# Graph layer on one core: rows of a group stored four to a partition, GpSimd's addition placed behind the neighbouring g_lo, mask sums one pair later

## Chip, cores and metric

One core of one Trainium2 chip. The metric is device time in microseconds (us) of one execution; lower is better. The engines are named as in the profile: PE (TensorE, matrix products; PEld is its weight load), DVE (VectorE), ACT (ScalarE), POOL (GpSimd) and SP (SyncE, which only issues transfers here).

## The reference, cut to what matters

`x` is 4096 x 256, `adj` a 4096 x 4096 matrix of zeros and ones; everything is float32. `adj` serves as both adjacencies.

```
h = relu(layernorm(x))
hs = h @ W_sa;  s_left = hs @ a[:256];  s_right = hs @ a[256:]
e  = where(adj != 0, exp(-leaky_relu(s_left[:, None] + s_right[None, :], 0.01)), 0)
x_a = (e / (sum(e, axis=1) + 1e-5)) @ hs
x_b = adj @ (h @ W_gcnb) + b_gcnb
gate_a = sigmoid([adj @ h, h] @ Wa.T + ba);  gate_b = sigmoid([adj @ h, h] @ Wb.T + bb)
out = x + sigmoid(gate_a * x_a + gate_b * x_b)
```

So there are two large products, `adj @ h` (called conv below) and `e @ h` (attn); the 256 x 256 weights are applied to their sums afterwards.

## The kernel before

**Tiling.** The 4096 target rows are 8 groups g of 512 (`GW`), the 4096 source nodes 32 blocks of 128. A pair p is two source blocks for one group: 16 pairs a group (`PG`), 128 in all (`NPAIR`). The adjacency comes from memory transposed, one tile `raw` (128 x 1024 float32, 512 KB) a pair, and it is loaded twice, once for conv and once for attn.

**Prologue.** `x` comes in 16 steps q of two blocks (`xin`). DVE takes statistics (L561), POOL the reciprocal deviation (`to_rstd`, L321 to L327: `veps`, `rstd`, `mr`, `nmr`), ACT writes the normalised `xn`, its float16 part `xh16` and its rounded part `x_hi`, POOL the remainder `xl16` (`rest_16`, L332), DVE the remainder `x_lo` and dot products (`junk`, L574). PE multiplies conv tiles of groups 0 and 1 meanwhile (L760, L761); tile q of group 0 needs `xl16` of step q.

**Main loop**, one turn for each pair on each engine. ACT: `to_exp` (L429, twice; `e_ps` in PSUM, two buffers) and `to_hi` of the pair before (L436, `g_hi`). DVE: `to_g` (L607, twice; `e_ps` from PSUM times the `raw` tile into `g_all`), in four turns of each group the dot products of the next group's own rows (`dots_l` once and `dots_gate` twice, `junk`, L574), then `to_lo` of the pair before (L614, `g_lo`, 128 x 1024, both inputs in SBUF). POOL: `to_esum` (L353) adds the pair's `g_all` into `esum`; after the 16th pair `etot` is the sum of its halves (L358). PE: 12 matrix products of 512 columns with `x_hi`, `x_lo`, `g_hi` and `g_lo` (L777 to L779), and in most turns one conv tile (8 products).

**What orders the work.** Each engine runs its own list, written out by the loops; semaphores tie them. `g_all`, `g_hi` and `g_lo` have three buffers, so `to_hi` and `to_lo` of pair p wait until PE is through pair p-3, and ACT and DVE run about three turns ahead of PE. `AFTER[p]` lists the conv tiles that PE takes behind pair p; `ENDS[g]` is the pair behind which conv of group g ends. Behind it come, by turn numbers counted from `ENDS[g]` or from `PG*g`: `sum_hi` on ACT and `sum_lo` on DVE (L455, L622: the PSUM sums into `s_hi` and `s_lo`), the products with the weights on PE (`rows_out`, L788; one block of 128 rows in each of four turns), and DVE's reads of them (`conv_out` L630, `mix` L662). Conv and attn share the buffers `s_hi`, `s_lo` and `post_ps`.

**The path of l.** `lcol` (the per-row left score) is a column a block in SBUF. `store_l` (L415) writes it to memory in 4-byte pieces and `load_l` (L421) reads it back as a row broadcast to all partitions (`lbc`). Both are issued from ACT's queue, and `load_l` waits for the store. In the prologue the store stands behind step q=5 and the x loads of later steps are issued from the same queue.

## Time and profile before

| | us |
|---|---|
| median of 3 runs | 732.33 |
| lowest, highest | 732.16, 732.51 |
| the profiled execution's own time | 728.91 |
| its span | 727.1 |
| PE busy in it | 665.3 |
| DVE busy in it | 579.5 |
| POOL busy in it | 441.5 |
| mean granted PE clock, as a share of full speed | 0.973 |

The span runs from the first to the last instruction. Around it lie 1.8 us of the profiled execution (728.91 less 727.1). Busy times of PE are those of its matrix products.

### The profile page before, as it was taken

What the parts mean: (1) busy time and instruction counts of PE and PEld (TensorE: products, weight loads), DVE (VectorE), ACT (ScalarE), POOL (GpSimd) and SP (SyncE); (2) the same over time, 40 slices, a digit from 0 to 9 for tenths busy, and PEclk for the clock granted to TensorE, in tenths of its full rate; (3) what the DMA queues carried; (4) which work ended last, traced back from release to release, by engine and by line L of the source; (5) the groups of instructions that cost most, each with busy time, mean ns of one, the idle gap of its engine ahead of it and who ended that gap; (6) DMA issues with size and microseconds to landing.
All of it is one profiled execution on the core that took longest, in us unless ns stands there. A gap on an engine that the chain in (4) does not pass through costs nothing.

```text
span 727.1 us, 9020 instructions
## 1 busy us (share of the span) xinstructions
PE 665.3 (92%) x3016; PEld 442.9 (61%) x3016; DVE 579.5 (80%) x926; ACT 402.3 (55%) x603; POOL 441.5 (61%) x204
## 2 busy tenths in 40 slices
PE   2759898999989998999989997899889997999996
PEld 1224376667657675667657675567566665667685
DVE  4939569878997879887997699795996799676694
ACT  4646555555554754656546546472655455555473
POOL 4637363774566654865487646694477445766782
PEclk9898999999999999999999999999999999999999
DMA  8697974496569856976588554974579755776440
GB/s 321 156 279 244 317 266 146 137 330 213 186 228 229 271 185 195 229 274 229 175 198 309 180 168 154 244 251 147 175 110 367 229 177 174 212 265 198 150 145 29
DMA packets 59550, 154.35 MB, mean 212 GB/s; under 512 B 9328, under 2 KB 25328, under 8 KB 59504
## 3 DMA queue, kind: packets, MB, share of 16 engines
q10 hardware_dynamic: 28336, 74.09, 34.3%
q1 hardware_dynamic: 31168, 79.70, 33.9%
q8 instruction: 23, 0.38, 0.2%
q14 instruction: 23, 0.19, 0.1%
HBM read 149.56 MB, written 4.21 MB: 211 GB/s over the span
## 4 chain that ended last, share of the span: by engine, by line
PE 62%; DVE 16%; issue 10%; DMA 9%; ACT 1%; POOL 1%; DVEq 0%; ACTq 0%
PE attn_ps L777 12%; PE attn_ps L779 11%; PE attn_ps L778 11%; PE conv_ps L760 10%; PE conv_ps L761 9%; PE post_ps L788 5%; DVE g_all L607 5%; DVE junk L574 5%; DVE g_lo L614 4%; DMA xin<-in_x 3%; DMA raw<-in_adjt 3%; DMA l_scratch<-lcol 2%; PE attn_ps L760 1%; PE attn_ps L761 1%; PE post_ps L814 1%
## 5 line engine op out<-in xcount | busy, mean ns | idle before, releaser
L353 POOL TENSOR_TENSOR esum<-esum,g_all 128x1024 f32<-128x1024 f32 x120 | 357.0, 2975 | 227.7 <-DVE g_all L607 223.3
L429 ACT ACTIVATE e_ps<-lbc,nr 128x512 f32<-128x512 f32 x256 | 169.5, 686 | 162.2 <-DVE g_all L607 127.6
L777 PE MATMUL attn_ps<-g_hi,x_hi 128*128 128x512 f32 x512 | 215.0, 420 | 26.2 <-DVE g_lo L614 24.6
L614 DVE TENSOR_TENSOR g_lo<-g_all,g_hi 128x1024 fp32r<-128x1024 f32 x128 | 203.6, 1590 | 12.0 <-ACT g_hi L436 11.8
L779 PE MATMUL attn_ps<-g_lo,x_hi 128*128 128x512 f32 x512 | 204.3, 399 | 0.0
L778 PE MATMUL attn_ps<-g_hi,x_lo 128*128 128x512 f32 x512 | 204.2, 399 | 0.0
L607 DVE SCALAR_TENSOR_TENSOR g_all<-e_ps,cap,raw 128x512 f32<-128x512 f32 x256 | 179.1, 741 | 25.2 <-issue 12.4
L760 PE MATMUL conv_ps<-raw,xh 128*128 128x512 bf16 x448 | 175.3, 391 | 6.0 <-DMA raw<-in_adjt 6.0
L761 PE MATMUL conv_ps<-raw,xl 128*128 128x512 bf16 x448 | 173.8, 388 | 0.0
L436 ACT ACTIVATE g_hi<-g_all 128x1024 fp32r<-128x1024 f32 x128 | 134.3, 1049 | 39.2 <-PE attn_ps L779 34.4
L777 PEld LDWEIGHTS attn_ps<-g_hi,x_hi 128*128 128x128 f32 x512 | 98.7, 193 | 54.9 <-DVE g_lo L614 29.7
L779 PEld LDWEIGHTS attn_ps<-g_lo,x_hi 128*128 128x128 f32 x512 | 98.5, 192 | 22.1
L778 PEld LDWEIGHTS attn_ps<-g_hi,x_lo 128*128 128x128 f32 x512 | 98.9, 193 | 19.1
L574 DVE CUSTOM_DVE_ANT_0 junk<-xg,gate_bc 128x256 f32<-128x256 f32 x56 | 95.7, 1744 | 0.0
L760 PEld LDWEIGHTS conv_ps<-raw,xh 128*128 128x128 f16 x448 | 43.1, 96 | 79.7 <-issue 26.7
L761 PEld LDWEIGHTS conv_ps<-raw,xl 128*128 128x128 f16 x448 | 43.6, 97 | 45.4 <-issue 0.8
L788 PE MATMUL post_ps<-w_hi,s_hi 128*128 128x258 f32 (+1 forms) x128 | 45.7, 357 | 0.6 <-DVE stage L662 0.6
L760 PE MATMUL attn_ps<-raw,xh 128*128 128x512 bf16 x64 | 28.8, 450 | 16.3 <-POOL xl L332 15.9
L788 PE MATMUL post_ps<-w_lo,s_hi 128*128 128x258 f32 (+1 forms) x128 | 36.1, 282 | 0.0
L788 PE MATMUL post_ps<-w_hi,s_lo 128*128 128x258 f32 (+1 forms) x128 | 36.1, 282 | 0.0
L630 DVE TENSOR_TENSOR stage<-post_ps,bias_bc 128x256 f32<-128x256 f32 x32 | 13.4, 420 | 23.3 <-PE post_ps L788 23.2
L561 DVE BATCH_NORM_STATS2 stats<-xin 128x6 f32<-128x256 f32 x32 | 12.0, 416 | 22.9 <-DMA xin<-in_x 22.9
(66 smaller groups left out, 457.6 us busy)
## 6 DMA issues: line engine op xcount, KB each, us to landing
raw<-in_adjt SPq DMA_DIRECT2D x128, 512.0 KB, 4.6
raw<-in_adjt ACTq DMA_DIRECT2D x128, 512.0 KB, 4.2
xres<-in_x SPq DMA_DIRECT2D x8, 512.0 KB, 13.2
xin<-in_x ACTq DMA_DIRECT2D x14, 256.0 KB, 6.9
xg<-in_x SPq DMA_DIRECT2D x7, 512.0 KB, 7.7
out<-xres SPq DMA_DIRECT2D x7, 512.0 KB, 3.5
lbc<-l_scratch ACTq DMA_DIRECT2D x8, 256.0 KB, 7.7
wraw<-in_weights ACTq DMA_DIRECT2D x1, 514.0 KB, 3.3
```

The lines of the kernel that those rows point to most:

```text
L353: pool.tensor_tensor(s, s, src, ALU.add).then_inc(esum_done, 1)
L429: act.activation(e_ps[:, n % 2, :], lbc[:, g % 2, :], ACT.Exp, bias=nr[:, j:j + 1], scale=-(1.0 - SLOPE)).then_inc(exp_done, 1)
L436: act.activation(g_hi[:, p % RH, :, :], g_all[:, p % RG, :, :], ACT.Copy).then_inc(ghi_done, 1)
L574: dve.tensor_tensor_reduce(out=junk[:, k % 2, :], in0=a, in1=w, scale=sign / XSC, scalar=0.0, op0=ALU.mult, op1=ALU.add, accum_out=to).the ...
L607: dve.scalar_tensor_tensor(out=g_all[:, p % RG, n % 2, :], in0=e_ps[:, n % 2, :], scalar=cap[:, j:j + 1], in1=raw[:, SLOT["g", p][0], n % ...
L614: dve.tensor_tensor(g_lo[:, p % RH, :, :], g_all[:, p % RG, :, :], g_hi[:, p % RH, :, :].bitcast(F32), ALU.subtract).then_inc(glo_done, 1)
L760: pe.matmul(acc[:, f, :], xh16[:, j, cols], m, start=(j == 0), stop=False)
L761: mm = pe.matmul(acc[:, f, :], xl16[:, j, cols], m, start=False, stop=(j == NB - 1))
L777: pe.matmul(attn_ps[:, f, :], x_hi[:, j, cols], hi, start=(j == 0), stop=False)
L778: pe.matmul(attn_ps[:, f, :], x_lo[:, j, cols], hi, start=False, stop=False)
L779: mm = pe.matmul(attn_ps[:, f, :], x_hi[:, j, cols], lo, start=False, stop=(j == NB - 1))
L788: mm = pe.matmul(out_cols, a[:, f, rows], w[:, f, cols], start=(i == 0), stop=(i == len(parts) - 1))
```

## The change

The work is the same. What moves:

- **Node order.** A group's 512 rows are now four to a partition (row 4p+k of the group is partition p of block k) instead of a partition's rows being 128 apart. The loads of x, the output, the host's layout of the adjacency and the sums follow. The i columns of a tile stay in natural order, so `sum_hi`, `sum_lo` and the `etot` addition read with a step of four floats (`by_block`) and write densely.
- **l in 16-byte pieces.** 128 pieces a store instead of 512. The store stands at q=7 (before 5) and turn +12 (before +11), the load at q=10 (before 9) and turn +14 (before +13).
- **POOL.** `to_esum(p)` waits in addition for `g_lo` of the pair in front; `final` stands one turn later; in the prologue `rest_16(q)` stands ahead of `to_rstd` of a later batch.
- **One turn later:** `sum_hi` and `sum_lo` of conv, `conv_out`, the gates, `shares`, `mix`, `to_tanh`. Those of attn's sums stay.
- **Conv tiles.** A group's first tile comes a turn later; the last two groups end at pairs 100 and 117 (before 101 and 119).

```diff
-    ENDS = [-2, 5, 23, 41, 58, 83, 101, 119]
+    ENDS = [-2, 5, 23, 41, 58, 83, 100, 117]
...
-        spots = [lo - (-(i + 1) * (hi - lo) // PG) for i in range(PG)]
+        spots = [lo + 1 - (-(i + 1) * (hi - lo - 1) // PG) for i in range(PG)]
...
-        xb = x.rearrange("(b p) d -> p b d", p=P)
+        xb = x.rearrange("(g p k) d -> p g k d", p=P, k=GB)
...
+        def by_block(ap):
+            return ap.rearrange("p (i k) -> p k i", k=GB)
...
                 pool.wait_ge(stt_done, 2 * p + 2)
+                if p:
+
+                    pool.wait_ge(glo_done, p)
...
-                    pool.tensor_tensor(etot[:, :], esum[:, 0, :], esum[:, 1, :], ALU.add).then_inc(merge_done, 1)
+                    pool.tensor_tensor(etot[:, :].rearrange("p (k i) -> p k i", k=GB), by_block(esum[:, 0, :]), by_block(esum[:, 1, :]),
+                                       ALU.add).then_inc(merge_done, 1)
...
             for q in range(PG):
+                rest_16(q)
                 if q % 2 == 0 and q // 2 + 2 < len(BATCH):
                     to_rstd(q // 2 + 2)
-                rest_16(q)
...
-                    if p == PG * g + PG + 9:
+                    if p == PG * g + PG + 10:
                         final(g)
...
-                    act.dma_start(l_dram[g, :, :].rearrange("b p -> p b"), lcol[:, g * GB:(g + 1) * GB]).then_inc(l_stored, 16)
+                act.dma_start(l_dram[g, :].rearrange("(p k) -> p k", k=GB), lcol[:, g * GB:(g + 1) * GB]).then_inc(l_stored, 16)
...
-                if q == 5:
+                if q == 7:
                     store_l(0)
...
-                    if p == ENDS[g] + 3:
+                    if p == max(ENDS[g] + 4, 1) - (g == 0):
                         sum_hi("conv", g)
...
-                        if p == PG * (g - 1) + 11:
+                        if p == PG * (g - 1) + 12:
                             store_l(g)
...
-                        if p == PG * (g - 1) + 13:
+                        if p == PG * (g - 1) + 14:
                             load_l(g)
...
-                        if p == ENDS[g] + 5 + ib:
+                        if p == ENDS[g] + 6 + ib:
                             conv_out(g, ib)
...
-                        if p == PG * g + PG + 4 + ib:
+                        if p == PG * g + PG + 5 + ib:
                             mix(g, ib)
```

The first place is POOL in the prologue. The names are those above; `xl` is `xl16`, `xh` is `xh16`. Before, from the batch of steps 2 and 3 on:

```order
L321 TENSOR_SCALAR veps<-mv 128x4 [waits mv_done]
L323 TENSOR_TENSOR rstd<-veps,half 128x4 [waits pow_step]
L325 TENSOR_TENSOR mr<-mv,rstd 128x4 [waits pow_step]
L327 TENSOR_SCALAR nmr<-mr 128x4 [waits pow_step]
L332 TENSOR_TENSOR xl<-xn,xh 128x512 [waits xh16_done] x2
```

And of the change:

```order
L336 TENSOR_TENSOR xl<-xn,xh 128x512 [waits xh16_done]
L325 TENSOR_SCALAR veps<-mv 128x4 [waits mv_done]
L327 TENSOR_TENSOR rstd<-veps,half 128x4 [waits pow_step]
L329 TENSOR_TENSOR mr<-mv,rstd 128x4 [waits pow_step]
L331 TENSOR_SCALAR nmr<-mr 128x4 [waits pow_step]
L336 TENSOR_TENSOR xl<-xn,xh 128x512 [waits xh16_done] x2
```

The remainder of an even step q no longer stands behind the statistics of steps q+2 and q+3.

The second place is POOL in the main loop, group 1. Before:

```order
L350 COPY esum<-g_all 128x1024 [waits merge_done,stt_done]
L353 TENSOR_TENSOR esum<-esum,g_all 128x1024 [waits esum_done,stt_done] x9
L363 TENSOR_TENSOR xres<-stage,xres 128x1024 [waits res_in,tanh_done]
L353 TENSOR_TENSOR esum<-esum,g_all 128x1024 [waits esum_done,stt_done] x6
L358 TENSOR_TENSOR etot<-esum 128x512 [waits den_mm,esum_done]
```

And of the change:

```order
L357 COPY esum<-g_all 128x1024 [waits merge_done,glo_done,stt_done]
L360 TENSOR_TENSOR esum<-esum,g_all 128x1024 [waits esum_done,glo_done,stt_done] x10
L371 TENSOR_TENSOR xres<-stage,xres 128x1024 [waits res_in,tanh_done]
L360 TENSOR_TENSOR esum<-esum,g_all 128x1024 [waits esum_done,glo_done,stt_done] x5
L365 TENSOR_TENSOR etot<-esum 128x512 [waits den_mm,esum_done]
```

Each addition has `glo_done` among its waits, and the output's addition (`xres`) stands behind one more pair.

The third place is DVE in the turns of pairs 20 to 22; the last of them is the first of group 1 with dot products (`dn`, `post_ps` and `ca` are `shares`, `stage` is `mix`). Before:

```order
L614 TENSOR_TENSOR g_lo<-g_all,g_hi 128x1024 [waits attn_done,ghi_done]
L649 TENSOR_TENSOR dn<-post_ps,ceps 128x4 [waits ceps_done,post_mm]
L652 RECIPROCAL post_ps<-dn 128x4 [waits dn_step]
L655 TENSOR_TENSOR ca<-post_ps,gate 128x4 [waits gate_done,dn_step]
L662 SCALAR_TENSOR_TENSOR stage<-post_ps,ca,stage 128x256 [waits dn_step,v_done,post_mm]
L607 SCALAR_TENSOR_TENSOR g_all<-e_ps,cap,raw 128x512 [waits ghi_done,esum_done,glo_done,adj_in3,exp_done]
L607 SCALAR_TENSOR_TENSOR g_all<-e_ps,cap,raw 128x512 [waits exp_done]
L614 TENSOR_TENSOR g_lo<-g_all,g_hi 128x1024 [waits attn_done,ghi_done]
L662 SCALAR_TENSOR_TENSOR stage<-post_ps,ca,stage 128x256 [waits v_done,post_mm]
L607 SCALAR_TENSOR_TENSOR g_all<-e_ps,cap,raw 128x512 [waits ghi_done,esum_done,glo_done,adj_in4,exp_done]
L607 SCALAR_TENSOR_TENSOR g_all<-e_ps,cap,raw 128x512 [waits exp_done]
L574 ISA junk,lcol<-xg,wl_bc 128x256 [waits own_done,xg_done]
```

And of the change, the same turns:

```order
L620 TENSOR_TENSOR g_lo<-g_all,g_hi 128x1024 [waits attn_done,ghi_done]
L613 SCALAR_TENSOR_TENSOR g_all<-e_ps,cap,raw 128x512 [waits ghi_done,esum_done,glo_done,adj_in5,exp_done]
L613 SCALAR_TENSOR_TENSOR g_all<-e_ps,cap,raw 128x512 [waits exp_done]
L620 TENSOR_TENSOR g_lo<-g_all,g_hi 128x1024 [waits attn_done,ghi_done]
L655 TENSOR_TENSOR dn<-post_ps,ceps 128x4 [waits ceps_done,post_mm]
L658 RECIPROCAL post_ps<-dn 128x4 [waits dn_step]
L661 TENSOR_TENSOR ca<-post_ps,gate 128x4 [waits gate_done,dn_step]
L668 SCALAR_TENSOR_TENSOR stage<-post_ps,ca,stage 128x256 [waits dn_step,v_done,post_mm]
L613 SCALAR_TENSOR_TENSOR g_all<-e_ps,cap,raw 128x512 [waits ghi_done,esum_done,glo_done,adj_in4,exp_done]
L613 SCALAR_TENSOR_TENSOR g_all<-e_ps,cap,raw 128x512 [waits exp_done]
L580 ISA junk,lcol<-xg,wl_bc 128x256 [waits own_done,xg_done]
```

`shares` and the first `mix` stand a turn later, and with them the reads of `post_ps`; `g_all`, the dot products and `g_lo` keep their order among themselves.

## Rows read from the trace of the kernel before

**Rows 1.** Stretches: us, busy (instructions) by engine, PE clock, DMA share, GB/s.

```profile
0.00:92.80 92.80, 64.95 (x241) 25.93 (x241) 59.84 (x184) 51.55 (x100) 48.36 (x65) 0.93 0.84 266
92.80:716.30 623.50, 596.07 (x2746) 413.15 (x2744) 514.70 (x729) 348.46 (x498) 393.13 (x140) 0.98 0.67 207
716.30:727.10 10.80, 4.28 (x33) 3.86 (x32) 5.00 (x13) 2.29 (x6) 0.00 (x0) 0.90 0.15 49
```

**Rows 2.** PE's waits from 92.8 to 716.3: us in total, times, longest.

```profile
PE attn_ps L777 <- DVE g_lo L614: 24.6, 11, 3.7
PE attn_ps L777 <- DVE s_lo L622: 1.5, 1, 1.5
PE conv_ps L760 <- DMA raw<-in_adjt: 1.2, 1, 1.2
```

**Rows 3.** Timeline of a dot-product turn and of the fourth: start, us, instruction.

```profile
184.49 1.40 DVE L607 SCALAR_TENSOR_TENSOR g_all<-e_ps,cap,raw 128x512 f32<-128x512 f32 x2
186.14 2.60 DVE L574 CUSTOM_DVE_ANT_0 junk<-xg,gate_bc 128x256 f32<-128x256 f32 x1
190.55 1.40 DVE L607 SCALAR_TENSOR_TENSOR g_all<-e_ps,cap,raw 128x512 f32<-128x512 f32 x2
...
206.51 2.58 DVE L574 CUSTOM_DVE_ANT_0 junk<-xg,gate_bc 128x256 f32<-128x256 f32 x1
...
185.97 2.50 POOL L353 TENSOR_TENSOR esum<-esum,g_all 128x1024 f32<-128x1024 f32 x1 [1.24 <-DVE g_all L607]
...
206.25 2.55 POOL L363 TENSOR_TENSOR xres<-stage,xres 128x1024 f32<-128x1024 f32 x1
...
210.49 0.50 PE L777 MATMUL attn_ps<-g_hi,x_hi 128*128 128x512 f32 x1 [2.11 <-DVE g_lo L614]
```

**Rows 4.** Tiles: durations ns min/median/max; and a timeline at 215 us.

```profile
L614 DVE TENSOR_TENSOR g_lo<-g_all,g_hi x128: 1207/1219/3400, 84.3 to 709.8; 128x1024 fp32r<-128x1024 f32 x128
...
L353 POOL TENSOR_TENSOR esum<-esum,g_all x120: 2350/3197/3469, 84.5 to 708.3; 128x1024 f32<-128x1024 f32 x120
...
215.48 9.99 POOL L353 TENSOR_TENSOR esum<-esum,g_all 128x1024 f32<-128x1024 f32 x3 [0.33 <-DVE g_all L607]
...
216.45 1.41 DVE L607 SCALAR_TENSOR_TENSOR g_all<-e_ps,cap,raw 128x512 f32<-128x512 f32 x2
```

**Rows 5.** PE timeline: a pair's products, a conv tile, the next pair.

```profile
257.15 0.39 PE L777 MATMUL attn_ps<-g_hi,x_hi 128*128 128x512 f32 x1
...
259.90 0.40 PE L760 MATMUL conv_ps<-raw,xh 128*128 128x512 bf16 x1
...
262.44 0.39 PE L777 MATMUL attn_ps<-g_hi,x_hi 128*128 128x512 f32 x1
```

**Rows 6.** Two of the 20 us stretches, columns as in the first group.

```profile
240.00:260.00 20.00, 20.00 (x96) 14.11 (x95) 15.56 (x20) 12.43 (x20) 12.26 (x5) 1.00 0.68 225
...
440.00:460.00 20.00, 17.00 (x66) 11.57 (x67) 19.96 (x25) 10.04 (x14) 13.95 (x5) 0.91 0.68 196
```

**Rows 7.** The prologue: timeline, l's transfer to landing, and one stretch.

```profile
44.81 0.75 DVE L561 BATCH_NORM_STATS2 stats<-xin 128x6 f32<-128x256 f32 x2 [9.17 <-DMA xin<-in_x]
...
50.63 0.54 POOL L321 TENSOR_SCALAR veps<-mv 128x4 f32<-128x4 f32 x1 [11.60 <-DVE mv L564]
...
54.20 0.59 PE L760 MATMUL attn_ps<-raw,xh 128*128 128x512 bf16 x1 [5.87 <-POOL xl L332]
...
l_scratch<-lcol ACTq DMA_DIRECT2D x1, 2.0 KB, 11.4
...
40.00:60.00 20.00, 12.38 (x42) 4.22 (x41) 11.92 (x39) 8.32 (x17) 6.29 (x8) 0.83 0.82 293
```

**Rows 8.** The sums' two halves and the last `etot`.

```profile
L622 DVE SCALAR_TENSOR_TENSOR s_lo<-attn_ps,s_hi 128x512 fp32r<-128x512 f32 x18 | 11.7, 688 | 9.0 <-ACT s_hi L455 9.0
...
L455 ACT ACTIVATE s_hi<-attn_ps 128x512 fp32r<-128x512 f32 x18 | 10.5, 595 | 23.0 <-PE attn_ps L779 16.1 <-PE post_ps L788 6.7
...
711.59 2.16 POOL L358 TENSOR_TENSOR etot<-esum 128x512 f32<-128x512 f32 x1
```

More of the change, by code:

```diff
@@ L93, in build @@
     BATCH_OF = {q: i for i, qs in enumerate(BATCH) for q in qs}
-    l_dram = nc.dram_tensor("l_scratch", [NG, GB, P], F32, kind="Internal").ap()
+    l_dram = nc.dram_tensor("l_scratch", [NG, GW], F32, kind="Internal").ap()
     with ExitStack() as top:
@@ L256, in load_x @@
             s = (2 * q) % XS
-            eng.dma_start(xin[:, s:s + 2, :], xb[:, 2 * q:2 * q + 2, :]).then_inc(x_in[q % (XS // 2)], 16)
+            eng.dma_start(xin[:, s:s + 2, :], xb[:, q // 2, q % 2 * 2:q % 2 * 2 + 2, :]).then_inc(x_in[q % (XS // 2)], 16)
         @block.sync
@@ L273, in load_res @@
                     sp.wait_ge(out_done, 16 * g)
-                sp.dma_start(xres[:, :, :], xb[:, g * GB:(g + 1) * GB, :]).then_inc(res_in, 16)
+                sp.dma_start(xres[:, :, :], xb[:, g, :, :]).then_inc(res_in, 16)
             def store_out(g):
                 sp.wait_ge(fin_done, g + 1)
-                sp.dma_start(ob[:, g * GB:(g + 1) * GB, :], xres[:, :, :]).then_inc(out_done, 16)
+                sp.dma_start(ob[:, g, :, :], xres[:, :, :]).then_inc(out_done, 16)
             load_x(sp, 0)
@@ L296, in _ @@
                         load_xg(g + 1)
-                    if p == PG * g + 25:
+                    if p == PG * g + 26:
                         store_out(g)
-                    if p == PG * g + 28:
+                    if p == PG * g + 29:
                         load_res(g + 1)
@@ L303, in _ @@
                 sp.wait_ge(fin_done, NG + ib)
-                sp.dma_start(ob[:, (NG - 1) * GB + ib, :], xres[:, ib, :]).then_inc(out_done, 16)
+                sp.dma_start(ob[:, NG - 1, ib, :], xres[:, ib, :]).then_inc(out_done, 16)
             sp.wait_ge(out_done, 16 * (NG - 1 + GB))
@@ L413, in store_l @@
                 act.wait_ge(own_done, own_dots(g) + (GB if g == 0 else 3 * GB))
-                with nc.allow_non_contiguous_dma(reason="a column of l a block"):
-                    act.dma_start(l_dram[g, :, :].rearrange("b p -> p b"), lcol[:, g * GB:(g + 1) * GB]).then_inc(l_stored, 16)
+                act.dma_start(l_dram[g, :].rearrange("(p k) -> p k", k=GB), lcol[:, g * GB:(g + 1) * GB]).then_inc(l_stored, 16)
             def load_l(g):
@@ L454, in sum_hi @@
                     ps = attn_ps if kind == "attn" or g == 0 else conv_ps
-                    act.activation(s_hi[:, f, :], ps[:, f, :], ACT.Copy, scale=1.0 / XSC).then_inc(shi_done, 1)
+                    act.activation(s_hi[:, f, :].rearrange("p (k i) -> p k i", k=GB), by_block(ps[:, f, :]), ACT.Copy, scale=1.0 / XSC).then_inc(shi_done, 1)
             def norm_own(g, k):
@@ L506, in _ @@
                     act.activation(w_hi[:, :, :], wraw[:, :, :], ACT.Copy).then_inc(whi_done, 1)
-                if q == 9:
+                if q == 10:
                     load_l(0)
@@ L528, in _ @@
                         sum_hi("attn", g)
-                    if p == ENDS[g] + 9 and p < NPAIR:
+                    if p == ENDS[g] + 10:
                         to_gate(g)
-                    if p == ENDS[g] + 10 and g < NG - 1:
+                    if p == ENDS[g] + 11 and g < NG - 1:
                         scale_conv(g)
-                    if p == PG * g + PG + 8:
+                    if p == PG * g + PG + 9:
                         to_tanh(g)
@@ L621, in sum_lo @@
                     dve.wait_ge(shi_done, 2 * k + f + 1)
-                    dve.scalar_tensor_tensor(out=s_lo[:, f, :], in0=ps[:, f, :], scalar=1.0 / XSC, in1=s_hi[:, f, :].bitcast(F32),
-                                             op0=ALU.mult, op1=ALU.subtract).then_inc(slo_done, 1)
+                    dve.scalar_tensor_tensor(out=s_lo[:, f, :].rearrange("p (k i) -> p k i", k=GB), in0=by_block(ps[:, f, :]), scalar=1.0 / XSC,
+                                             in1=s_hi[:, f, :].bitcast(F32).rearrange("p (k i) -> p k i", k=GB), op0=ALU.mult, op1=ALU.subtract).then_inc(slo_done, 1)
             def conv_out(g, ib):
@@ L714, in _ @@
                 for g in range(NG):
-                    if p == ENDS[g] + 3:
+                    if p == max(ENDS[g] + 4, 1) - (g == 0):
                         sum_lo("conv", g)
@@ L719, in _ @@
                     for ib in range(GB):
-                        if p == ENDS[g] + 5 + ib:
+                        if p == ENDS[g] + 6 + ib:
                             conv_out(g, ib)
-                    if p == ENDS[g] + 9 and p < NPAIR:
+                    if p == ENDS[g] + 10:
                         gates(g)
-                    if p == PG * g + PG + 4:
+                    if p == PG * g + PG + 5:
                         shares(g)
                     for ib in range(GB):
-                        if p == PG * g + PG + 4 + ib:
+                        if p == PG * g + PG + 5 + ib:
                             mix(g, ib)
             g = NG - 1
-            gates(g)
             sum_lo("attn", g)
```

9 lines of the change are left out of this document (4 added, 5 removed).

## Prediction

> **What bounds the kernel now.** I read the stretches first, then PE's waits, then the timeline around one wait. The prologue lasts 92.8 us, until the first attn product; then come 623.5 us in which PE is busy for 596.1, and a tail of 10.8 [rows 1]. The main loop is therefore PE's own, with 27.4 us of holes. All but 2.7 us of these holes have one name: 24.6 us in 11 waits for `g_lo` of DVE [rows 2].
>
> The timeline shows how DVE comes to be late. It runs about three turns ahead of PE; in the four turns with dot products its turn takes 190.55 - 184.49 = 6.06 us [rows 3], while PE needs 2.75 us for a pair's 12 products and 2.54 for a conv tile with one block of `rows_out`, 5.29 together [rows 5]. In the turn of 6.06 one dot product lasts 2.60 us and ends as POOL's addition ends (186.14 + 2.60 = 188.74; 185.97 + 2.50 = 188.47); in the fourth turn a second dot product lasts 2.58, beside POOL's `xres` addition [rows 3]. The same is seen on `g_lo`: at best 1.21 us, at worst 3.40; and POOL's addition is 2.35 at best, 3.20 in the median, that is longer when `g_lo` got in first [rows 4]. So the two engines exclude each other on instructions that read two operands from SBUF. `g_all`, which reads one of its big operands from PSUM, isn't held up: 1.41 us for two in the middle of 9.99 us of POOL [rows 4]. After four such turns DVE is behind, and PE stands for 2.11 us [rows 3].
>
> A hole has a second price. Of the 20 us stretches of the main loop seven show a granted clock of 0.91 or 0.92, like the one from 440 to 460 us, and the rest 1.00 [rows 6]. 0.085 x 20 = 1.7 us lost in each, 11.9 in all; it agrees with 0.98 over 623.5 us [rows 1]. The lower of PE's two levels is 1.2 GHz and the upper 2.4; in the stretch shown PE's busy time is 17.00 of 20, so it fell after PE had stood.
>
> In the prologue DVE waits 9.17 us for `xin`, POOL's `veps` then stands 11.60 us for DVE, and PE 5.87 for POOL's `xl16`, which is queued behind `veps`. The transfer in front of these x loads is l's store, 2 KB that take 11.4 us to land [rows 7]. That stretch runs at 0.83, which is 3.4 us of clock in 20.
>
> **The change part by part.**
>
> *POOL's wait.* The addition of pair p now starts as `g_lo` of pair p-1 ends. Queued behind it on POOL are only later additions, `etot` and `final`; DVE waits for them three pairs later at `g_all`, PE two pairs later at `rows_out`. On DVE two `g_all` (1.40, not held up) follow at once. A dot-product turn is then: 2.5 us of addition plus some 0.1 of signalling, then what needs the shared access, three dot products at 0.35 (estimate: the held one ends 0.27 us after POOL, and the turn's remainder 6.06 - 1.40 - 2.60 - 1.2 = 0.9 holds two others and a `mix`) and `g_lo` 1.2. That is 2.6 + 1.05 + 1.2 = 4.85 us instead of 6.06. In the fourth turn the `final` addition (2.55) is now a turn later, away from the dot products. PE needs 5.29 or, without `rows_out`, about 4.55; over four turns DVE loses at most 4 x 0.3 = 1.2 us on PE, and it is about two PE pairs (10 us) ahead. The `g_lo` holes in these turns close.
>
> The Trainium skill, "SBUF — State Buffer", section "Who interferes with whom", says that whichever of the two starts first holds the access for its whole instruction and the other blocks fully. By that the collision isn't abolished, only its order is fixed: 2.6 - 1.4 = 1.2 us of it remain in every turn that isn't paced by PE. The 4.85 us above hold that remainder, so the sum is the same by both.
>
> In a pair without a conv tile (29 of 128; before too) PE needs only 2.75 and DVE now 2.6 + 1.2 = 3.8. Most stand alone, covered by DVE's lead. At the end there are ten in a row (118 to 127; before eight): PE 10 x 2.75 + 4 x 0.71 = 30.3 us (2.75 / 12 x 8 = 1.83 for a conv tile leaves 0.71 for a block of `rows_out`), DVE with its lead ready for the last after about 28. I take 0.5 us lost.
>
> *Sums, conv_out and mix a turn later.* ACT's `sum_hi` waits for the last conv tile and for earlier `rows_out`, and its next `e_ps` and `g_hi` stand behind it; what PE loses by that is among the 24.6. Behind `g_lo` of turn `ENDS`+4 PE is a full pair further, so the wait is over when ACT comes. `sum_lo` (two at 0.69 [rows 8]) beside a dot-product turn makes 4.85 into at most 5.3: covered. Price zero, gain in the 24.6.
>
> *Prologue.* `xl16` of even steps no longer waits for x of later steps, and the x loads wait less. The hole of 5.87 us closes; so do the 3.4 us of clock behind it. PE's start of full load, when both groups' tiles are multiplied, comes some 2 us earlier: the `xl16` of an even step sheds the four small instructions of a batch, which take 54.20 - 50.63 less about 1.3 for `xl16` itself (half of the 2.5 of a 128 x 1024 addition [rows 3]), 2.3 us. Against this I set 1 us, since from there PE depends on adjacency tiles, which come no faster. Sum 5.9 + 3.4 + 2 - 1 = 10.3. Bounds: 0 (x loads as late as before at another step) and 13.
>
> *Strided reads.* Sixteen `sum_hi` and `sum_lo` read PSUM with a step of 16 bytes; dense they cost 0.60 and 0.69 for a half [rows 8]. Nothing in the trace has such a step. Below: no change. Above: a factor, treated as a rival. For `etot` (2.16, of it part is waiting for `g_lo` [rows 8]; it ends at 713.75, and PE's last product of the loop at 716.3) there are over 2 us to spare. Price zero.
>
> *x, residual and output in longer runs.* Same bytes, nothing on PE's path but in the prologue; zero.
>
> **The sum**, against the profiled execution, 728.9 us, span 727.1. Holes: 24.6 go, but lists as tight as these leave one or two new ones, for which I keep 3: -21.6. Clock: of seven falls two stay (the hole of 1.5 at `s_lo` and the 1.2 for a tile remain): -8.5. Prologue -10.3. Tail +0.5. Together -39.9, so 689.0. The median of the runs is 3.4 above the profiled execution; holes and clock falls are what can vary between executions and fewer are left, so I add about a third of it: **690 us**.
>
> **The rivals.**
>
> *A: the prologue keeps its stall.* For it: the x loads, the tiles and l's store share the same engines, and the first 92.8 us show them 0.84 busy [rows 1]. Against: `xl16` no longer stands behind it. Time 690 + 10 = 700.
>
> *B: the new wait makes DVE and POOL the bound where PE has little to do.* 3.8 against 2.75 in 29 pairs is up to 29 x 1.05 = 30 us if no lead covered it; with half covered 15, plus three clock falls of 1.7: 690 + 20 = 710. For it: group 4's tiles are spread thinly, with dot products among them. Against: the lead of 10 us.
>
> *C: POOL isn't the cause; the holes come from the sums' order or something else and stay in part.* Then only prologue and half of the holes go: 690 + 15 = 705.
>
> *D, on the other side: the 16-byte step slows the sums.* At each of 8 group borders PE waits for `s_hi` and `s_lo` of the old group, 2 x 0.60 + 0.69 = 1.89 us, covered by a conv tile of some 1.8. With a factor f the border costs 1.89f - 1.8, and a clock fall of 1.7. The gain of 40 is eaten at 8 x (1.89f - 1.8 + 1.7) = 40, f = 2.7; at f = 4 the time is 690 + 8 x 7.5 = 750. For it: no row with that step. Against: these instructions go element by element at 512 in 0.6 us, with no sign of reading wider. The Trainium skill, "GPSIMD Engine Reference", section "7. Performance pitfalls for Q7 kernels", gives 50% more for a step over 8 bytes on GpSimd; it speaks of that engine alone. Were it so here too, f = 1.5 would stay below 2.7.
>
> **How the numbers follow.** Forecast as summed, 678 to 697: 0.60. A: 0.15. B: 0.10. C: 0.08. D: 0.04. No change at all (within 0.2%, which is about what a measurement of this kernel can tell): 0.03, if holes merely move. The lower end is the forecast with all holes gone, the prologue at 13 and no offset: 690 - 3 - 3.4 - 2.7 - 1.2 = about 679. The upper end takes in A and most of B and C: 710. Range 678 to 710. Faster by over 0.2% is everything but D and the last: 0.93; same 0.03; slower 0.04.
>
> **What would show it.** In the profile after: the dot product with `gate_bc` near 1.2 us instead of 2.6 for the first of a turn, and a short one elsewhere; `g_lo` seldom above 2.5 us; POOL's addition near 2.4 in the median; PE's waits for `g_lo` under 5 us; at most two or three stretches with a clock below 1.00; the first attn product at 80 to 84 us; l's store landing in under 5 us; `s_hi` and `s_lo` at 0.6 and 0.7 a half. The prediction is wrong if waits for `g_lo` stay above 12 us, if PE gets a new wait for an adjacency tile or for `s_lo`, or if the sums take over 1.6 us a half.

## The result

| | before | after |
|---|---|---|
| median of 4 runs each, us | 732.25 | 676.73 |
| lowest, highest | 730.27, 732.51 | 675.80, 678.04 |
| profiled execution, its span | 728.91, 727.1 | 675.8, 673.8 |
| mean granted PE clock | 0.973 | 0.995 |

The ratio is 0.9249 with an interval of [0.9226, 0.9271]: faster, in the predicted direction, but 1.3 us below the lower end of the range (678) and 13.3 below the forecast of 690.

The stretches of the profile after, columns as in [rows 1]: prologue, main loop, tail.

```profile
0.00:78.20 78.20, 58.76 (x237) 24.64 (x241) 54.84 (x181) 48.76 (x97) 41.70 (x63) 0.96 0.85 299
78.20:663.00 584.80, 578.45 (x2701) 405.98 (x2744) 457.88 (x733) 346.55 (x503) 336.41 (x141) 1.00 0.68 223
663.00:673.80 10.80, 4.23 (x32) 3.84 (x32) 5.00 (x13) 2.24 (x5) 0.61 (x1) 1.00 0.15 49
```

Prologue 92.8 to 78.2 (-14.6; predicted -10.3), main loop 623.5 to 584.8 (-38.7; predicted 21.6 + 8.5 = 30.1), tail unchanged (predicted +0.5). DVE is busy for 57 us less in the loop and POOL for 57 less, for the same work. All of PE's waits in the main loop, against [rows 2]:

```profile
PE attn_ps L782 <- DVE s_lo L628: 1.5, 1, 1.5
PE post_ps L793 <- DVE s_lo L628: 1.3, 1, 1.3
```

The tiles (durations in ns, min/median/max), which answer to [rows 4]:

```profile
L620 DVE TENSOR_TENSOR g_lo<-g_all,g_hi x128: 1204/1226/3189, 74.1 to 656.0; 128x1024 fp32r<-128x1024 f32 x128
L580 DVE CUSTOM_DVE_ANT_0 junk<-xg,gate_bc x56: 410/414/421, 92.6 to 554.6; 128x256 f32<-128x256 f32 x56
L580 DVE CUSTOM_DVE_ANT_0 junk<-xg,wl_bc x28: 411/934/1509, 91.7 to 553.9; 128x256 f32<-128x256 f32 x28
L360 POOL TENSOR_TENSOR esum<-esum,g_all x120: 2376/2401/3466, 75.5 to 658.2; 128x1024 f32<-128x1024 f32 x120
```

And the two longest of all engines' waits:

```profile
POOL esum L360 <- DVE g_lo L620: 240.4, 109, 7.0
ACT g_hi L443 <- PE attn_ps L784: 162.2, 88, 3.4
```

No dot product with `gate_bc` lasts over 0.42 us now. What is left of the collision is 0.5 us in the first dot product of a turn (`wl_bc`, 0.93 us in the median). ACT stands 162.2 us for PE's old buffers: the engines ahead of PE have their full lead. POOL's 240 us of waiting cost nothing. One dot-product turn, to be laid beside [rows 3]:

```profile
171.09 2.40 POOL L360 TENSOR_TENSOR esum<-esum,g_all 128x1024 f32<-128x1024 f32 x1 [2.90 <-DVE g_lo L620]
...
171.53 1.40 DVE L613 SCALAR_TENSOR_TENSOR g_all<-e_ps,cap,raw 128x512 f32<-128x512 f32 x2
172.84 0.94 DVE L580 CUSTOM_DVE_ANT_0 junk<-xg,wl_bc 128x256 f32<-128x256 f32 x1
...
175.04 1.22 DVE L620 TENSOR_TENSOR g_lo<-g_all,g_hi 128x1024 fp32r<-128x1024 f32 x1 [0.56 <-ACT g_hi L443]
...
176.83 1.40 DVE L613 SCALAR_TENSOR_TENSOR g_all<-e_ps,cap,raw 128x512 f32<-128x512 f32 x2
```

The addition runs beside `g_all`, and DVE then waits for ACT, which waits for PE: the next `g_all` starts 176.83 - 171.53 = 5.3 us later, at PE's own pace. The transfers that changed, with the median us to landing (before: `xres` 13.2, `out` 3.5, `l_scratch` 12.0, the first of the last in [rows 7]):

```profile
xres<-in_x SPq DMA_DIRECT2D x8, 512.0 KB, 6.8
out<-xres SPq DMA_DIRECT2D x7, 512.0 KB, 3.9
l_scratch<-lcol ACTq DMA_DIRECT2D x8, 2.0 KB, 5.5
```

The first line is the one stretch of 20 us ahead of the tail with a clock below 1.00. Before there were two in the prologue, the one in [rows 7] and the one of the second line, which is of the profile before:

```profile
20.00:40.00 20.00, 12.81 (x49) 5.09 (x51) 17.50 (x68) 14.25 (x31) 13.93 (x18) 0.83 0.69 220
```

```profile
20.00:40.00 20.00, 16.28 (x55) 5.92 (x54) 15.61 (x62) 14.41 (x31) 14.40 (x18) 0.83 0.76 134
```

### The profile page after: what moved, and what is told of

Read it like the earlier page. It is cut to its first block, busy times and chain, and to the rows that moved or that the text cites. A ratio compares the mean times of both kernels' runs of the same rounds, so it can differ in the third digit from the quotient of the medians.

```text
span 673.8 us, 8971 instructions
## 1 busy us (share of the span) xinstructions
PE 641.4 (95%) x2967; PEld 434.5 (64%) x3016; DVE 517.7 (77%) x926; ACT 397.5 (59%) x603; POOL 378.7 (56%) x204
## 3 DMA queue, kind: packets, MB, share of 16 engines
q10 hardware_dynamic: 23472, 74.09, 32.7%
## 4 chain that ended last, share of the span: by engine, by line
PE 87%; DVE 4%; DMA 4%; issue 2%; ACT 1%; POOL 1%; DVEq 0%; ACTq 0%
PE attn_ps L782 16%; PE attn_ps L783 16%; PE attn_ps L784 16%; PE conv_ps L766 15%; PE conv_ps L765 13%; PE post_ps L793 7%; DMA raw<-in_adjt 2%; PE attn_ps L765 1%; DVE junk L580 1%; DMA xin<-in_x 1%; PE attn_ps L766 1%; DVE g_all L613 1%; PE post_ps L819 1%; DMA wst<-in_wsat 1%; DVE s_lo L628 0%
## 5 line engine op out<-in xcount | busy, mean ns | idle before, releaser
L360 POOL TENSOR_TENSOR esum<-esum,g_all 128x1024 f32<-128x1024 f32 x120 | 294.9, 2457 | 241.6 <-DVE g_lo L620 240.4
L620 DVE TENSOR_TENSOR g_lo<-g_all,g_hi 128x1024 fp32r<-128x1024 f32 x128 | 199.6, 1560 | 78.1 <-ACT g_hi L443 77.7
L443 ACT ACTIVATE g_hi<-g_all 128x1024 fp32r<-128x1024 f32 x128 | 135.1, 1056 | 176.4 <-PE attn_ps L784 162.2
L782 PE MATMUL attn_ps<-g_hi,x_hi 128*128 128x512 f32 x512 | 210.6, 411 | 1.5 <-DVE s_lo L628 1.5
L783 PE MATMUL attn_ps<-g_hi,x_lo 128*128 128x512 f32 x512 | 200.2, 391 | 0.0
L784 PE MATMUL attn_ps<-g_lo,x_hi 128*128 128x512 f32 x512 | 199.9, 390 | 0.0
L436 ACT ACTIVATE e_ps<-lbc,nr 128x512 f32<-128x512 f32 x256 | 166.1, 678 | 29.6 <-DVE g_all L613 20.1
L765 PE MATMUL conv_ps<-raw,xh 128*128 128x512 bf16 x403 | 156.7, 389 | 2.2 <-DMA raw<-in_adjt 2.1
L765 PE MATMUL attn_ps<-raw,xh 128*128 128x512 bf16 x64 | 26.0, 407 | 10.3 <-POOL xl L336 9.9
L793 PEld LDWEIGHTS post_ps<-w_hi,s_hi 128*128 128x128 f32 x128 | 24.1, 188 | 8.3 <-issue 1.7
L628 DVE SCALAR_TENSOR_TENSOR s_lo<-attn_ps,s_hi 128x512 fp32r<-128x512 f32 x18 | 11.7, 687 | 20.7 <-ACT s_hi L462 20.7
L462 ACT ACTIVATE s_hi<-attn_ps 128x512 fp32r<-128x512 f32 x18 | 10.5, 595 | 26.4 <-PE attn_ps L784 19.6
```

The costliest lines, as they stand in the source:

```text
L360: pool.tensor_tensor(s, s, src, ALU.add).then_inc(esum_done, 1)
L436: act.activation(e_ps[:, n % 2, :], lbc[:, g % 2, :], ACT.Exp, bias=nr[:, j:j + 1], scale=-(1.0 - SLOPE)).then_inc(exp_done, 1)
L443: act.activation(g_hi[:, p % RH, :, :], g_all[:, p % RG, :, :], ACT.Copy).then_inc(ghi_done, 1)
L620: dve.tensor_tensor(g_lo[:, p % RH, :, :], g_all[:, p % RG, :, :], g_hi[:, p % RH, :, :].bitcast(F32), ALU.subtract).then_inc(glo_done, 1)
L628: dve.scalar_tensor_tensor(out=s_lo[:, f, :].rearrange("p (k i) -> p k i", k=GB), in0=by_block(ps[:, f, :]), scalar=1.0 / XSC, in1=s_hi[:, ...
L765: pe.matmul(acc[:, f, :], xh16[:, j, cols], m, start=(j == 0), stop=False)
```

## The experiments

The theory at the start was the prediction's: the wait on POOL is the bulk, and l's small pieces matter in the prologue only. Each of the first eight takes one part of the change away or does one part alone. Ratios are against the kernel before, measured beside each run (its median was 728 to 733 us), so runs are compared by their ratios and not by their times. "Loop" is from PE's first attn product to its last, in the one profiled execution.

**e1: the changed kernel without POOL's wait.**

```diff
-                if p:
-                    pool.wait_ge(glo_done, p)
```

> The change without POOL's wait for g_lo, all else as changed. Theory (the wait keeps additions and dot products apart): the dot products with gate_bc last 2.6 us again, PE waits for g_lo between 10 and 25 us in 5 to 11 holes, clock falls return; 700 to 715 us. Rival (the turns did it, the wait is incidental): under 682 us, PE's waits for g_lo under 3 us even with long dot products.

689.41 us, ratio 0.9426 [0.9386, 0.9466]: the wait is worth (0.9426 - 0.9249) x 732 = 13 us here, between the two theories. The collision is back:

```profile
L577 DVE CUSTOM_DVE_ANT_0 junk<-xg,gate_bc x56: 411/1503/2628, 93.0 to 571.6; 128x256 f32<-128x256 f32 x56
```

PE's waits in its loop:

```profile
PE post_ps L790 <- DVE s_lo L625: 4.2, 1, 4.2
PE attn_ps L779 <- DVE s_lo L625: 3.6, 2, 2.1
PE attn_ps L779 <- DVE g_lo L617: 1.9, 2, 1.4
```

DVE is busy for 532 us in the loop instead of 458, but the holes at `g_lo` are 1.9 us, not 24.6. So the collision alone isn't enough for the holes.

**e2: the kernel before with nothing but the wait.**

```diff
                 pool.wait_ge(stt_done, 2 * p + 2)
+                if p:
+                    pool.wait_ge(glo_done, p)
```

> The kernel before with POOL's wait for g_lo and nothing else. Theory: most of the main loop's holes go, dot products with gate_bc at 0.41 us, main loop 590 to 600 us instead of 623.5, prologue still 92 to 93 us; 700 to 708 us. Rival (turns): the holes that hang on ACT's sum waits and on l's store stay, over 12 us of them with their clock falls; 715 us or more.

726.88 us (10 runs), ratio 0.9930 [0.9894, 0.9967]: 5 us. This is the run that broke the theory. PE's waits in its loop:

```profile
PE conv_ps L762 <- DMA raw<-in_adjt: 17.8, 4, 7.0
PE conv_ps L763 <- DMA raw<-in_adjt: 8.9, 1, 8.9
PE attn_ps L779 <- DVE s_lo L624: 1.5, 1, 1.5
PE attn_ps L779 <- DVE g_lo L616: 0.9, 2, 0.6
```

The 24.6 us at `g_lo` are gone as predicted, and 26.7 us of waiting for adjacency tiles stand in their place, which weren't to be seen before (1.2 in [rows 2]).

**e3: the changed kernel with the old turns** (`ENDS`, `spots`, sums, `conv_out`, gates, `mix`, `final`, output and residual, which the change also issues a turn later, at +26 and +29 for +25 and +28; three of some fifteen places).

```diff
-    ENDS = [-2, 5, 23, 41, 58, 83, 100, 117]
+    ENDS = [-2, 5, 23, 41, 58, 83, 101, 119]
...
-                    if p == max(ENDS[g] + 4, 1) - (g == 0):
+                    if p == ENDS[g] + 3:
...
-                    if p == PG * g + PG + 10:
+                    if p == PG * g + PG + 9:
```

> The change with the turns of the sums, conv_out, gates, shares, mix, to_tanh, final and the conv tiles' places (ENDS) as before; wait, node order, l's path and prologue as changed. Theory: with dot-product turns of 4.85 us DVE keeps its lead, one or two holes of 1 to 3 us return where ACT stands in sum_hi: 679 to 684 us. Rival (the turns carry half of the gain): 690 us or more.

683.40, ratio 0.9344 [0.9294, 0.9393]: worth 7 us, as expected.

**e4: the changed kernel with the old prologue** (POOL's order, l's first store and load).

```diff
-                rest_16(q)
                 if q % 2 == 0 and q // 2 + 2 < len(BATCH):
                     to_rstd(q // 2 + 2)
+                rest_16(q)
...
-                if q == 7:
+                if q == 5:
                     store_l(0)
...
-                if q == 10:
+                if q == 9:
                     load_l(0)
```

> The change with the prologue's order as before: rest_16 behind to_rstd, l's store at step 5 and its load at step 9 (still in 16-byte pieces). Theory (order on POOL's and ACT's lists gave most of the prologue's gain): first attn product at 86 to 90 us instead of 78.2; 684 to 690 us. Rival (the piece size gave it): first attn product by 80 us; under 679 us.

680.96, ratio 0.9305 [0.9253, 0.9357]: worth 4 us, less than the theory's 7 to 13. Its interval overlaps that of the change. In the profiled execution the first attn product is at 85.2 us, 7 later than in the change, and the loop is as short (583.2 us).

**e5: the changed kernel with l stored in 4-byte pieces** (512 of them; the values land in the old order of rows while all else keeps the new one, so the rows of a group get each other's l and this part of the computation is changed).

```diff
-                act.dma_start(l_dram[g, :].rearrange("(p k) -> p k", k=GB), lcol[:, g * GB:(g + 1) * GB]).then_inc(l_stored, 16)
+                with nc.allow_non_contiguous_dma(reason="a column of l a block"):
+                    act.dma_start(l_dram[g, :].rearrange("(b p) -> p b", b=GB), lcol[:, g * GB:(g + 1) * GB]).then_inc(l_stored, 16)
```

> The change with l stored in 512 pieces of 4 bytes, as before, at the changed places (the values then land in the old order, so rows of a group get each other's l; nothing else differs). Theory as on record (l's path off PE's way in the main loop): prologue up to 3 us longer, main loop as after; 677 to 682 us. Rival (found in the run with the wait alone: while l's 4-byte store is under way the DMA engines are busy and move 15 GB/s, and conv tiles come 4 to 9 us late): l's store lands in 10 us or more, PE gets waits for raw of 10 to 25 us in all, clock falls return; 695 to 715 us.

692.75, ratio 0.9456 [0.9413, 0.9499]: 15 us, the largest single part, where the theory had under 6. About half of it is in the prologue (first attn product at 85.9 us for 78.2), half in the loop (592.7 us for 584.8). ACT waits 64.9 us for l (50.6 at `lbc`, 14.3 at `l_scratch`), the store takes 11.6 us to land, and PE waits 5.9 us for tiles in the loop. Nearly all of that (4.0 and 1.7) follows two of the seven stores of the loop, the two that have the output issued about 1 us behind them; these two outputs take 12.9 and 12.4 us to land. The other outputs, issued 1.4 to 2.4 us ahead of a store or with none near, take 2.9 to 5.4 us, so that the median is 3.9 as in the change. One of the two, and PE's wait after it:

```profile
426.38 0.45 ACTq L423 DMA_DIRECT2D l_scratch<-lcol  x1
427.16 0.34 SPq L282 DMA_DIRECT2D out<-xres  x1
...
444.40 0.63 PE L767 MATMUL conv_ps<-raw,xl 128*128 128x512 bf16 x1 [3.95 <-DMA raw<-in_adjt]
```

**e6: the same 512 pieces, but of 16 bytes** (the changed store, three times more into other memory, and `load_l` waits for all).

```diff
...
+                for c in range(3):
+                    act.dma_start(l_more[c, g, :].rearrange("(p k) -> p k", k=GB), lcol[:, g * GB:(g + 1) * GB]).then_inc(l_stored, 16)
...
-                act.wait_ge(l_stored, 16 * (g + 1))
+                act.wait_ge(l_stored, 64 * (g + 1))
```

> The change with l's store in 16-byte pieces issued four times, to four places (512 pieces again, 8 KB). If the number of pieces costs: landing 10 us or more, waits for raw as with the 4-byte pieces, 695 us or more. If it is the 4-byte size, or the order in which one transfer's pieces go: landing under 8 us, 677 to 682 us (three more issues of about 0.4 us on ACT's queue a group).

685.92, ratio 0.9365 [0.9319, 0.9412]: 8.5 of the 15 us. It lies between: the number of pieces costs a good half, and pieces of 4 bytes cost more than as many of 16. By the profiled executions the number costs in the prologue (84.1 us) and hardly in the loop (586.0 us, no wait for a tile), so the loop's part of e5 goes with the 4 bytes, as far as one execution of each can show. The three additional issues are in the 8.5.

**e7: the sums and `etot` read densely** (mask sums of nodes land in the wrong order: this part of the computation is changed).

```diff
-            return ap.rearrange("p (i k) -> p k i", k=GB)
+            return ap.rearrange("p (k i) -> p k i", k=GB)
```

> The change with sum_hi, sum_lo and etot reading densely instead of with a step of four floats (the sums then stand in the wrong node order; nothing else differs). Theory: s_hi and s_lo take 0.6 and 0.7 us either way, etot falls from 2.12 to about 1.3 us, off the path; 675.5 to 677.5 us. Rival (the step costs at the borders): the two waits for s_lo of 1.3 and 1.5 us shrink, 672 us or less.

676.42, ratio 0.9248 [0.9197, 0.9300]: no difference. The strided reads cost nothing on ACT and DVE (`s_hi` of attn's sums 0.595 us in the mean before, after and in e7); on POOL they cost time that nobody waits for (last section).

**e8: in the prologue, DVE's statistics of step 4 behind the dot products of step 1.**

```diff
-                if q + 3 < PG:
+                if q + 3 < PG and q != 1:
                     stat(q + 3)
...
+                if q == 1:
+                    stat(q + 3)
```

> The change with DVE's statistics of step 4 behind the remainder and dot products of step 1 instead of ahead of them (they wait 3.35 us for x there). Theory (the 6.98 us hole at 19 us hangs on the dot products behind that wait): the hole shrinks by 3 us or more, first attn product 2 to 4 us earlier; 672 to 675 us. Rival (adjacency tiles limit the prologue): hole filled, but the wait for raw at 73 us grows by as much; 676 to 677 us.

675.77, ratio 0.9231 [0.9185, 0.9277]: no difference. The hole at `xl16` falls from 6.99 to 5.31 us, less than the 3 us of the theory, and the wait for a tile later on rises from 2.1 to 3.0; the first attn product stays (78.4 for 78.2). So a hole shorter by 1.7 us did not end the prologue earlier.

Three runs then asked whether the parts add up. In them "pieces" is the 16-byte store, and "turns" all places in the lists, the prologue's too. One thing is mixed in: with the old turns the 4-byte kernels also have the old node order, in which x, the residual and the output move in 1 KB runs; with the new turns they have the new one.

**e9: the kernel before with the pieces alone.** Against before only the new node order (`xb`, `ob`, `by_block` and the loads, sums and host layout that follow it), `l_dram`, `store_l` and `load_l` differ.

> The kernel before with the new node order and l stored in 128 pieces of 16 bytes; no wait on POOL, the old turns, the old prologue. Theory: l's store of 512 pieces of 4 bytes is a burden of its own (16 us when it is put back into the changed kernel), which before shows as late x loads in the prologue and as late buffers around it in the loop, while the holes at g_lo come from the collision of DVE and POOL and stay. So 732 - 16 = 716, within 712 to 722, with PE's waits for g_lo in the main loop still above 15 us. Rival: before, the holes at g_lo hide the store's effect (both delay the same turns), and the pieces alone give little: 724 to 732.

715.37, ratio 0.9831 [0.9806, 0.9856]: 12 us, where the theory had 16. The prologue ends at 82.1 us instead of 92.8, and the loop loses 5 of its 623.5 us. The trace has 45,983 packets for 59,550 before; 3,072 fewer are l's, the rest comes of the longer runs of x, residual and output. What of the 12 us those runs give was not separated. PE's waits in it, and the loop as a stretch:

```profile
PE attn_ps L781 <- DVE g_lo L618: 22.1, 10, 3.6
PE attn_ps L781 <- DVE s_lo L626: 1.5, 1, 1.5
```

```profile
82.10:700.30 618.20, 594.46 (x2746) 411.91 (x2744) 511.03 (x730) 349.67 (x499) 405.40 (x140) 0.98 0.62 209
```

**e10: pieces and wait, old turns.** As e9, with the two lines of e2.

> The same with POOL's wait as well: node order, 16-byte pieces and the wait, but the old turns and the old prologue. Theory: these two are the core of the change and each opens what the other closes; what is left to the changed kernel is the turns (6.7 us) and the prologue (4.2 us), so 676.7 + 10.9 = 687.6, within 684 to 692. Rival: turns and wait depend on each other too (the holes at g_lo close only with the sums a turn later): 698 to 712, with waits for g_lo or s_lo above 10 us in the loop.

681.59, ratio 0.9372 [0.9331, 0.9413], which is 686 us beside 732 and within the theory. Of PE's waits in the loop almost nothing is left; behind them the loop as a stretch:

```profile
PE attn_ps L784 <- DVE s_lo L629: 2.0, 2, 1.5
PE attn_ps L784 <- DVE g_lo L621: 0.9, 2, 0.6
PE conv_ps L767 <- DMA raw<-in_adjt: 0.5, 1, 0.5
```

```profile
81.50:667.60 586.10, 582.71 (x2746) 405.95 (x2744) 456.17 (x730) 348.45 (x499) 349.93 (x141) 1.00 0.65 221
```

**e11: new turns alone, with 4-byte pieces and no wait.** The edits of e1 and e5 together.

> The changed kernel without POOL's wait and with l in 512 pieces of 4 bytes; turns and prologue stay as changed. Theory (the two add up): 676.7 + 12.7 + 16.1 = 705.5, within 701 to 711. Rival (they hit the same turns, and one delay hides the other): 692 to 699. A second rival (they feed each other, since a lead that is spent on one is missing for the other): above 711.

714.42, ratio 0.9808 [0.9774, 0.9842]: above both, the second rival. PE waits 16.5 us for tiles in the loop, and 4.2 for `s_lo`.

The eight corners, time as a share of before:

| | old turns | new turns |
|---|---|---|
| neither | 1 | 0.981 (e11) |
| wait | 0.993 (e2) | 0.946 (e5) |
| pieces | 0.983 (e9) | 0.943 (e1) |
| both | 0.937 (e10) | 0.925 (the change) |

One part alone gives 0.7 to 1.9%, any two 5.4 to 6.3%, all three 7.5%. Because of the node order the steps down the left column (1 to 0.983, 0.993 to 0.937) hold the longer runs too, and so do the steps to the right in the first two rows; the steps down the right column are l's pieces alone. The waits say why the parts need each other. The holes at `g_lo` close by the wait (e2: 0.9 us left) or by the new turns (e11: 2.0 left); the pieces alone don't touch them (e9: 22.1). But where they close with 4-byte pieces, waits for tiles come up (26.7 us in e2, 16.5 in e11, 5.9 in e5), with 16-byte pieces they don't (e1, e10). So one part opens what another has to cover.

The timelines show what has moved. Before, the output was issued first and l's store 3.4 us later:

```profile
208.83 0.40 SPq L278 DMA_DIRECT2D out<-xres  x1
...
212.26 0.51 ACTq L415 DMA_DIRECT2D l_scratch<-lcol  x1
```

In e2, where DVE isn't held up any more, the dot products and with them l's store are earlier, and the two go out together:

```profile
203.23 0.45 ACTq L417 DMA_DIRECT2D l_scratch<-lcol  x1
203.77 0.40 SPq L278 DMA_DIRECT2D out<-xres  x1
```

The output takes 3.5 us to land in the median before, and 11.8 in e2.

Left was the link from a 2 KB store to a tile. In e2 SP stood 43.0 us for the output's landing before it could issue the next residual, with tile loads queued behind. That gave a theory (SP's queue) and a rival (the transfers themselves).

**e12: e2 with the next residual's load four turns later.**

```diff
-                    if p == PG * g + 28:
+                    if p == min(PG * g + 32, NPAIR - 1):
                         load_res(g + 1)
```

> The kernel before with POOL's wait, l still in 4-byte pieces, and SP's load of the next residual four turns later, so that SP doesn't stand for the output's landing (43.0 us in 7 waits in the run with the wait alone) and its tile loads go out. Theory (SP's queue is the link): PE's waits for adjacency tiles in the loop fall from 26.7 us to under 8, time 727 - 20 = 707, within 700 to 714. Rival (the transfers themselves are held up: 15 GB/s while l's store was under way): the tiles come as late as before, 720 to 730.

724.28, ratio 0.9896 [0.9865, 0.9927]: as e2. SP's stand for the output is gone (3.0 us), the waits for tiles are not (26.6). That stand isn't the link.

**e13: e12 with the output's store four turns later too.**

```diff
-                    if p == PG * g + 25:
+                    if p == PG * g + 29:
                         store_out(g)
```

> The same, and the output's store four turns later too, so that the 512 KB of output and residual don't share the time of l's 4-byte store. Theory (SP's queue): as the run before, within 4 us. Rival (what l's store holds up is whatever travels beside it, the output and xg above all): with the output out of its way l lands sooner, and this kernel is at least 6 us faster than the run before. If neither moves anything, 720 to 730, l's store delays the tiles of PE directly.

696.24, ratio 0.9521 [0.9475, 0.9568]: 27 us faster than e12 by moving one issue ((0.9896 - 0.9521) x 732). In e12 the stores go out together. Its timeline, the issues and PE's wait:

```profile
200.03 0.45 ACTq L417 DMA_DIRECT2D l_scratch<-lcol  x1
200.57 0.40 SPq L278 DMA_DIRECT2D out<-xres  x1
201.02 1.23 SPq L251 DMA_DIRECT2D raw<-in_adjt  x2
202.29 0.88 SPq L267 DMA_DIRECT2D xg<-in_x  x1
...
214.93 0.61 PE L762 MATMUL conv_ps<-raw,xh 128*128 128x512 bf16 x1 [4.63 <-DMA raw<-in_adjt]
```

And stretches of 4 us of it, columns as in [rows 1]:

```profile
202.00:206.00 4.00, 3.92 (x19) 2.66 (x19) 3.95 (x5) 4.00 (x8) 2.78 (x2) 1.00 1.50 135
206.00:210.00 4.00, 4.00 (x22) 3.14 (x20) 3.17 (x6) 1.02 (x2) 2.78 (x2) 1.00 1.17 66
210.00:214.00 4.00, 0.29 (x2) 0.00 (x0) 1.61 (x2) 0.73 (x2) 2.40 (x2) 1.00 0.85 174
214.00:218.00 4.00, 3.08 (x9) 1.12 (x9) 0.00 (x0) 1.55 (x2) 0.08 (x1) 0.57 1.06 399
```

The DMA engines are busy throughout (a share of 0.85 to 1.50; it can pass 1 because a packet's whole time counts in the stretch in which it starts), and move 135 and 66 GB/s where they later do 399. The issues in e13, and its stretches:

```profile
200.82 0.45 ACTq L417 DMA_DIRECT2D l_scratch<-lcol  x1
...
213.31 0.44 SPq L278 DMA_DIRECT2D out<-xres  x1
```

```profile
202.00:206.00 4.00, 3.92 (x18) 3.02 (x18) 3.95 (x5) 4.00 (x7) 2.78 (x2) 1.00 1.03 357
206.00:210.00 4.00, 4.00 (x21) 2.89 (x20) 4.00 (x7) 1.81 (x3) 2.79 (x2) 1.00 1.04 105
210.00:214.00 4.00, 4.00 (x22) 2.60 (x21) 2.35 (x3) 0.10 (x1) 2.79 (x2) 1.00 1.38 85
```

The tiles get through (357 GB/s) ahead of the slow stretch, and PE doesn't stand; its waits for tiles in the loop are 3.5 us, and the loop lasts 589.8 us where e12's lasts 622.3. l's store lands no sooner (11.4 us in both), and neither does the output (13.3 us in the median for 11.5, though it is issued 6 to 16 us behind the store), so the rival's reason was off: what is saved is the tiles between. Both runs keep the 4-byte store, so in the loop most of its harm hangs on its meeting the output.

The landings of single tiles say how far. A tile of the loop lands 4.3 us after its issue in the median of before and of e5. If it is issued within 7 us behind l's 4-byte store and the output went out ahead of the store, it takes 10.9 us before and 11.0 in e5, and PE, whose tiles are loaded ahead, hardly waits. If the output is issued just behind the store, it takes 14.7 in e5, and PE waits. Behind the changed kernel's store the two figures are 5.5 and 6.7. So the store alone slows the tiles, and the output adds some 4 us that use up the rest of the lead. It doesn't do so by its place in SP's queue alone, since tiles issued from ACT's queue behind the same store take as long (16.7 and 14.7 us in e5). What exactly in the transfers does it was not separated.

**e14: the changed kernel with the residual three turns later.**

```diff
-                    if p == PG * g + 29:
+                    if p == min(PG * g + 32, NPAIR - 1):
```

> The changed kernel with SP's load of the residual three turns later (32 instead of 29). There SP stands only 5.0 us in three waits for the output's landing, and PE waits for no tile in the loop: 676 to 677, no difference from the changed kernel. It would be a difference of over 2 us only if the residual's place crowds the transfers of l and xg.

676.54 (6 runs), ratio 0.9259 [0.9236, 0.9282]: no difference. No run beats the changed kernel by more than can be told apart.

## Why the prediction was wrong

**The collision: right.** DVE and POOL exclude each other; with POOL behind `g_lo` the dot products are short (0.41), `g_lo`'s holes are gone, POOL's addition is 2.40 in the median. By the Trainium skill, "SBUF — State Buffer", "Who interferes with whom", only the order of the two would be fixed, and about half a microsecond of collision does remain in each dot-product turn: the trace agrees.

**The step that failed: "In the main loop the store has three turns before its data are used, so little of it is on the path."** I asked only who waits for l, and not what travels beside it. The 4-byte store costs 15 us when it alone is put back (e5), about 7.9 of them in the loop by the profiled executions, and it must go, or be kept off the output (e13), for the wait to bear fruit: with it, PE's 24.6 us at `g_lo` turn into 26.7 at tiles (e2). So it was wrong to book all holes on POOL's wait: [rows 2] names what released PE, not what comes up when DVE is on time and its stores move. The sum came near only because the forecast was for all parts together; that is luck, for by the same booking the kernel with the wait alone (e2) was expected at 700 to 708 us, and it took 727.

**The terms of the sum**, 689.0 forecast for the profiled execution against 675.8, so 13.2 us missed. All lean the same way. The lower end of the range already had all holes and clock falls gone and 13 us of gain in the prologue; what put the time below it is the prologue, 1.6 us past its recorded bound, and the 2.3 us and 0.5 us at the end of this list:

- Prologue, 4.3 us (-14.6 for -10.3). The mechanism was half wrong: a hole of 6.99 us at `xl16` stays; of two stretches at 0.83 one is gone, which is the 3.4 us of clock. Both the transfers and the lists give something. By the profiled executions the first attn product is at 88.0 to 92.8 us with the old prologue, the old node order and 4-byte pieces (before, e2, e12, e13), at 81.5 to 85.2 with the old prologue and 16-byte pieces (e10, e9, e4), at 83.0 and 85.9 with the new prologue and 4-byte pieces (e11, e5), and at 76.1 to 81.7 with both (after, e1, e3, e7, e8, e14). The spread of 3 to 6 us within a row is the accuracy of such a reading, so a part of the 4.3 can be chance. How much the longer runs of x give, which the prediction put at zero, no run shows.
- Clock in the loop, 3.4 us (-11.9 for -8.5). I kept two falls for holes of 1.5 and 1.2 us; holes of 1.5 and 1.3 remained and no stretch of the loop is below 1.00.
- Holes, 2.9 us (-24.5 for -21.6). The 3 us for new ones weren't needed: 2.8 remain, where 2.7 had stood beside `g_lo` before.
- PE's own time in the loop, some 2.3 us less, which no run explains.
- The tail, 0.5. The ten pairs in a row cost nothing.

The terms add to 13.4; the other 0.2 is outside the span (2.0 us for 1.8).

**The rivals.** A (prologue stall) was right in the hole and wrong in the time. B (DVE and POOL bound) fell: 162 us of ACT's waiting for PE show the lead. C (POOL isn't the cause) was half the truth, for another reason than mine: the holes close by the new turns too (e1, e11), and what stood in the way besides was a transfer. D (stride) fell by e7. A wait for a tile was named as a sign of failure; it was there, but in e2, not in the change, whose pieces prevent it.

## What to carry to other kernels

When a late engine is made punctual, what it issues moves too: before booking a hole as gain, ask which transfers then meet. Judge a small scattered store by what travels beside it, and keep it away from large transfers (e12 against e13) or in fewer and larger pieces. Where two engines block each other, tie the one with slack behind the other's instruction.
